# Moving the softmax reciprocals of a second attention from the probabilities to the heads

**Trace summary.** One profiled execution on the slowest core, in us unless ns is written; L12 is line 12 of the kernel. 1 busy time (PEld: TensorE's weight loads), 2 busy tenths in 40 slices (PEclk: granted clock), 3 DMA queues, 4 the chain that ended last, 5 costly groups with the idle time before them and its releaser, 6 DMA issues.

```text
span 208.0 us, 4614 instructions; the slowest of 8 cores (206.8 to 208.0 us)
## 1 busy us (share of the span) xinstructions
PE 197.3 (95%) x1702; PEld 165.2 (79%) x1702; DVE 138.9 (67%) x301; ACT 143.3 (69%) x402; POOL 78.8 (38%) x69
## 2 busy tenths in 40 slices
PE   6999999999999999899999898899999999999994
PEld 6899778878887788788787787799876666778993
DVE  3694597623569989886967866643458988587532
ACT  2687697873668899786966675544649989568661
POOL 2208696576800765663501063400059800012200
PEclk9998899989999999999999999999999999999999
DMA  3899999971200005000002901420231000000001
GB/s 68 251 330 305 337 333 336 338 263 30 74 0 3 0 2 205 0 0 3 0 5 96 287 25 23 77 54 0 44 71 37 0 3 2 3 2 3 0 3 44
DMA packets 5714, 19.01 MB, mean 91 GB/s; under 512 B 1166, under 2 KB 2252, under 8 KB 4540
## 3 DMA queue, kind: packets, MB, share of 16 engines
q1 hardware_dynamic: 5692, 18.72, 30.0%
HBM read 16.93 MB, written 0.23 MB: 83 GB/s over the span
## 4 chain that ended last, share of the span: by engine, by line
PE 67%; DVE 10%; ACT 9%; issue 8%; DMA 2%; POOL 1%; SPq 1%; DVEq 0%; ACTq 0%; POOLq 0%
PE banks L237 13%; PE banks L223 10%; PE banks L228 9%; PE banks L224 9%; PE banks L641 3%; PE banks L819 3%; PE banks L791 3%; PE banks L1143 3%; ACT d_probs L1259 3%; ACT b_probs L883 3%; PE banks L805 2%; DMA wq_raw<-in_wq 2%; PE banks L598 2%; PE banks L628 2%; PE banks L614 2%
## 5 line engine op out<-in xcount | busy, mean ns | idle before, releaser
L883 ACT ACTIVATE b_probs<-banks,b_neg_max 112x375 f32<-112x375 f32 x32 | 18.1, 572 | 3.8 <-DVE b_neg_max L871 3.7
L277 POOL TENSOR_TENSOR ln_rstd<-ln_var_eps,minus_half 112x1 f32<-112x1 f32 (+1 forms) x7 | 4.2, 602 | 41.8 <-DVE ln_var_eps L263 41.7
L237 PE MATMUL banks<-ctxT,wk_hi 128*128 128x378 f32 x60 | 18.8, 368 | 0.3 <-ACT b_probs L883 0.3
L1259 ACT ACTIVATE d_probs<-banks,d_neg_max 112x375 f32<-112x375 f32 x32 | 18.2, 578 | 0.1
L894 DVE TENSOR_SCALAR b_probs<-b_probs,b_rsums 112x375 f32<-112x375 f32 x32 | 17.6, 589 | 0.6
L237 PE MATMUL banks<-wv_hi,ctxT 128*126 128x512 f32 (+1 forms) x54 | 16.6, 367 | 0.0
L1247 DVE TENSOR_REDUCE d_neg_max<-banks 112x2 f32<-112x750 f32 x16 | 15.0, 937 | 1.8 <-PE banks L1143 1.4
L871 DVE TENSOR_REDUCE b_neg_max<-banks 112x2 f32<-112x750 f32 x16 | 14.9, 932 | 0.7 <-PE banks L791 0.2
L843 ACT ACTIVATE b_k_hi<-banks 128x378 fp32r<-128x378 f32 x16 | 7.8, 490 | 8.8 <-PE banks L237 8.8
L237 PE MATMUL banks<-ctxT,wk_lo 128*128 128x378 f32 x40 | 13.5, 337 | 0.0
L819 PE MATMUL banks<-b_probsT,b_v 126*64 126x112 f32 x192 | 12.7, 267 | 0.6 <-ACT b_probsT L904 0.5
(11 more groups left out here) (175 smaller groups left out, 630.6 us busy)
## 6 DMA issues: line engine op xcount, KB each, us to landing
wp_raw<-in_wp SPq DMA_DIRECT2D x1, 2048.0 KB, 23.3
w_raw<-in_w SPq DMA_DIRECT2D x2, 1024.0 KB, 7.5
wk_raw<-in_wk SPq DMA_DIRECT2D x4, 256.0 KB, 6.1
wv_raw<-in_wv SPq DMA_DIRECT2D x2, 512.0 KB, 8.7
wk_raw<-in_wk SPq DMA_DIRECT2D x1, 1024.0 KB, 14.1
wv_raw<-in_wv SPq DMA_DIRECT2D x1, 1024.0 KB, 16.9
wo<-in_wo SPq DMA_DIRECT2D x1, 1024.0 KB, 20.4
wq_raw<-in_wq SPq DMA_DIRECT2D x1, 1024.0 KB, 22.4
```

The source lines that it names most:

```text
L237: ins = nc.tensor.matmul(out, c if turned else w, w if turned else c, start=(i == 0), stop=(i == len(passes) - 1))
L883: nc.scalar.activation(k.b_P[:, 2 * (w % B_BUFS) + j, 0:S], k.bank[2 * p + j][0:N, 0:S], ACT.Exp, bias=k.b_nm[:, p, j:j + 1], accum_out=k. ...
L1259: nc.scalar.activation(k.d_P[:, i % 2, 2 * half + j, 0:S], k.bank[2 * half + j][0:N, 0:S], ACT.Exp, bias=k.d_nm[:, half, j:j + 1], accum_o ...
```

**Timings so far.**

| | before |
|---|---|
| time, median of 2 runs | 211.15 us (210.02 to 212.28) |
| the profiled execution: time | 209.87 us |
| the profiled execution: span of the slowest core | 208.0 us (206.8 to 208.0 over the cores) |
| busy: TensorE matmul, weight load | 197.3 us (95%), 165.2 us (79%) |
| busy: VectorE, ScalarE, GpSimd | 138.9 us (67%), 143.3 us (69%), 78.8 us (38%) |
| chain that ended last | TensorE 67%, VectorE 10%, ScalarE 9%, issue 8% |

**Reference program.**

```python
def _attn(xq, xc, Wq, Wk, Wv, Wo, bo):
    q, k, v = heads(xq @ Wq), heads(xc @ Wk), heads(xc @ Wv)   # 16 heads of 64
    scores = einsum('bnhd,bshd->bhns', q, k) * 64 ** -0.5
    attn = softmax(scores, axis=-1)
    out = einsum('bhns,bshd->bnhd', attn, v).reshape(B, N, 1024)
    return out @ Wo + bo

x = _attn(_ln(x, g1, b1), _ln(x, g1, b1), ...) + x    # first attention
x = _attn(_ln(x, g2, b2), context, ...) + x           # second attention: the change
x = _geglu_ff(_ln(x, g3, b3), ...) + x
...
```

**Patch.** The probabilities are turned and multiplied with the values as they come from the exponential. VectorE still takes the reciprocals of the sums. Ahead of the product with the values, TensorE makes two more matmuls in a step: the reciprocals of a head, repeated over 64 columns as weights, times the identity, so that they stand in bank 6 along the tokens, on the partitions of that head. VectorE copies them to SBUF and multiplies the heads by them into a new tile; the high and low half are made from that tile, the low half later in VectorE's order. Some values of the second batch are made at later steps, GpSimd's addition of a bias row is split in two, and two dummy matmuls at the program's start are dropped.

```diff
     k.ln_st, k.ln_mv, k.ln_rs = stay("ln_stats", [N, B, 6]), stay("ln_mean_var", [N, B, 2]), stay("ln_rstd", [N, B])
     k.ln_ve, k.half = stay("ln_var_eps", [N, B]), stay("minus_half", [N, B])
     k.a_nm, k.a_sm, k.a_rc = [stay(f"a_{n}", [N, 2, 2, 4]) for n in ("neg_max", "sums", "rsums")]
-    k.b_nm, k.b_sm, k.b_rc = [stay(f"b_{n}", [N, 2, 2]) for n in ("neg_max", "sums", "rsums")]
+    k.b_nm, k.b_sm = [stay(f"b_{n}", [N, 2, 2]) for n in ("neg_max", "sums")]
+    k.b_rc = stay("b_rsums", [N, 4, 2])
+    k.b_o, k.b_rT = stay("b_oT", [128, N]), stay("b_rsums_turned", [128, N])
     k.d_nm, k.d_sm, k.d_rc = stay("d_neg_max", [N, 2, 2]), stay("d_sums", [N, B, H]), stay("d_rsums", [N, H])
     k.warm = stay("warm", [1, 2])
 
...
             nc.gpsimd.tensor_copy(hi, raw).then_inc(k.hi_pool, 1)
         lo(w)
 
-    def add_row(r, row):
-
-        for b in range(B):
+    def add_row(r, row, first=0, last=B):
+
+        for b in range(first, last):
             pool.wait_ge(k.ln_normed, B * r + b + 1)
             nc.gpsimd.tensor_tensor(k.x[:, b, :], k.x[:, b, :], k.rows[:, row, :], ALU.add).then_inc(k.x_biased, 1)
 
...
     lo("ctx1", "wo2a", "wo2b")
     lo("wk3", "wv3", "wp0", "wp1", "wp2", "wp3", "wfa", "wfb")
     norm_pool(nc, pool, k, 2, 0)
-    pool.wait_ge(k.b_norm, B_STEPS)
+    pool.wait_ge(k.b_rcp, B_STEPS)
     hi_lo("wq3")
     pool.wait_ge(k.b_av, U * B)
     nc.gpsimd.memset(k.d_P[:, :, :, S:SP].rearrange("p q j n -> p (q j) n"), 0.0).then_inc(k.pad3_set, 1)
+    add_row(2, 2, 0, 1)
     norm_pool(nc, pool, k, 2, 1)
-    add_row(2, 2)
+    add_row(2, 2, 1)
     d_pool_value_biases(nc, pool, k)
     pool.wait_ge(k.ln_lo, 4 * B)
     for b in range(B):
...
 Q_BANK = [6] + [7] * (U - 1)
 AHEAD = 3
 K_BANK = [4, 2, 0, 4, 5] + [2 * ((n - AHEAD + 1) % 2) for n in range(5, B_STEPS)]
-V_STEP = {7: 6, 8: 7, 9: 8, 11: 9, 12: 10, 13: 11}
+V_STEP = {7: 6, 8: 7, 10: 8, 11: 9, 13: 10, 14: 11}
 V_BANK = [1, 3, 1, 2, 3, 0] + [2 * ((w + 1) % 2) + 1 for w in V_STEP]
 
 B_PROJECT = {9: (0, 0, 4), 12: (0, 4, 8), 14: (1, 0, 2), 15: (1, 2, 3), 16: (1, 3, 6), 17: (1, 6, 7), 18: (1, 7, 8)}
...
 
 
 def b_tensor_turn(nc, pe, k, w):
-    pe.wait_ge(k.b_norm, w + 1)
+    pe.wait_ge(k.b_exp, 2 * w + 2)
     if w == 0:
         pe.wait_ge(k.pad2_set, 1)
         pe.wait_ge(k.b_kl_done, 5)
...
     pe.wait_ge(k.b_pt_act, w + 1)
     pe.wait_ge(k.b_pt_dve, w + 1)
     pe.wait_ge(k.b_v_out, 2 * NS * t + NS * (u // 4 + 1))
-    pe.wait_ge(k.b_ol_done, w)
+    pe.wait_ge(k.b_rcp, w + 1)
+    pe.wait_ge(k.b_o_out, w)
+    for j in range(2):
+        nc.tensor.matmul(k.bank[6][64 * j:64 * j + 64, 128:128 + N], k.b_rc[:, w % 4, j:j + 1].to_broadcast([N, DH]),
+                               k.ident[0:N, 0:N], start=True, stop=True, tile_position=(0, 64 * j))
     for s in range(NS):
         for j in range(2):
             h = 2 * u + j
...
                              accum_out=k.b_sm[:, p, j:j + 1]).then_inc(k.b_exp, 1)
 
 
-def b_vector_norm(nc, dve, k, w):
+def b_vector_rsums(nc, dve, k, w):
     p = w % 2
     dve.wait_ge(k.b_exp, 2 * w + 2)
-    nc.vector.reciprocal(k.b_rc[:, p, :], k.b_sm[:, p, :]).then_inc(k.b_rcp, 1)
-    dve.wait_ge(k.b_rcp, w + 1)
-    for j in range(2):
-        at = k.b_P[:, 2 * (w % B_BUFS) + j, 0:S]
-        ins = nc.vector.tensor_scalar(at, at, k.b_rc[:, p, j:j + 1], None, ALU.mult)
-    ins.then_inc(k.b_norm, 1)
+    nc.vector.reciprocal(k.b_rc[:, w % 4, :], k.b_sm[:, p, :]).then_inc(k.b_rcp, 1)
 
 
 def b_scalar_turned(nc, act, k, w):
...
 
 
 def b_scalar_heads(nc, act, k, w):
-    act.wait_ge(k.b_av, w + 1)
-    nc.scalar.activation(k.b_oh[:, w % U, :], k.bank[6][:, 0:N], ACT.Copy).then_inc(k.b_oh_done, 1)
+    act.wait_ge(k.b_o_out, w + 1)
+    nc.scalar.activation(k.b_oh[:, w % U, :], k.b_o[:, :], ACT.Copy).then_inc(k.b_oh_done, 1)
 
 
 def b_vector_heads(nc, dve, k, w):
+    dve.wait_ge(k.b_av, w + 1)
+    nc.vector.tensor_copy(k.b_rT[:, :], k.bank[6][:, 128:128 + N]).then_inc(k.b_rT_out, 1)
+    dve.wait_ge(k.b_rT_out, w + 1)
+    dve.wait_ge(k.b_ol_done, w)
+    nc.vector.tensor_tensor(k.b_o[:, :], k.bank[6][:, 0:N], k.b_rT[:, :], ALU.mult).then_inc(k.b_o_out, 1)
+
+
+def b_vector_heads_lo(nc, dve, k, w):
     dve.wait_ge(k.b_oh_done, w + 1)
-    nc.vector.tensor_tensor(k.b_ol[:, w % U, :], k.bank[6][:, 0:N], f32(k.b_oh[:, w % U, :]), ALU.subtract
+    nc.vector.tensor_tensor(k.b_ol[:, w % U, :], k.b_o[:, :], f32(k.b_oh[:, w % U, :]), ALU.subtract
                             ).then_inc(k.b_ol_done, 1)
 
 
...
 
 def tensor_program(nc, pe, k):
     pe.wait_ge(k.ident_set, 2)
-    keep_clock(nc, k, 7, 9)
+    keep_clock(nc, k, 7, 7)
     for b in range(B):
         norm_turn(nc, pe, k, 0, b)
     keep_clock(nc, k, 7, 4)
...
         if w == B_STEPS - 1:
             b_vector_maxima(nc, dve, k, w)
         if w >= B_STEPS - 2:
-            b_vector_norm(nc, dve, k, w - 1)
+            b_vector_rsums(nc, dve, k, w - 1)
         if w < B_STEPS - 1:
             b_vector_maxima(nc, dve, k, w)
+        if 4 <= w < B_STEPS - 1:
+            b_vector_heads_lo(nc, dve, k, w - 4)
         if 1 <= w < B_STEPS - AHEAD:
             b_vector_keys(nc, dve, k, w + AHEAD)
         if w == 0:
             b_vector_queries(nc, dve, k, 2)
         if 0 < w < B_STEPS - 2:
-            b_vector_norm(nc, dve, k, w - 1)
+            b_vector_rsums(nc, dve, k, w - 1)
         if w >= B_STEPS - 2:
             b_vector_turned(nc, dve, k, w - 2)
         if w >= B_STEPS - 2:
             b_vector_heads(nc, dve, k, w - 3)
+            b_vector_heads_lo(nc, dve, k, w - 3)
         if w == 12:
             add_to_x(nc, dve, k, 1, 0, k.bank[7], k.b_y_mm, 1, B + 1)
         if w == 13:
             norm_stats(nc, dve, k, 2, 0)
         if w == 14:
             norm_apply(nc, dve, k, 2, 0)
-    b_vector_norm(nc, dve, k, B_STEPS - 1)
+    b_vector_rsums(nc, dve, k, B_STEPS - 1)
     b_vector_turned(nc, dve, k, B_STEPS - 2)
     b_vector_heads(nc, dve, k, B_STEPS - 3)
+    b_vector_heads_lo(nc, dve, k, B_STEPS - 3)
     b_vector_turned(nc, dve, k, B_STEPS - 1)
     d_vector_keys(nc, dve, k, 0)
     b_vector_heads(nc, dve, k, B_STEPS - 2)
+    b_vector_heads_lo(nc, dve, k, B_STEPS - 2)
     d_vector_keys(nc, dve, k, 1)
     b_vector_heads(nc, dve, k, B_STEPS - 1)
+    b_vector_heads_lo(nc, dve, k, B_STEPS - 1)
     norm_full(nc, dve, k, 2, 0)
     add_to_x(nc, dve, k, 1, 1, k.bank[7], k.b_y_mm, 2, B + 2)
     norm_stats(nc, dve, k, 2, 1)
```

More of the change, by code:

```diff
@@ L99, in semaphores @@
         "b_v_mm b_v_out b_scores b_max b_exp b_rcp")
[L100 to L103, removed]
+    k.b_o_out, k.b_turned, k.b_pt_act, k.b_pt_dve, k.b_av, k.b_oh_done = sem(
+        "b_o_out b_turned b_pt_act b_pt_dve b_av b_oh_done")
+    k.b_ol_done, k.b_y_mm, k.b_rT_out = sem(
+        "b_ol_done b_y_mm b_rT_out")
     k.c_value_mm, k.c_gate_mm, k.c_gelu, k.c_hidden, k.c_hh, k.c_hl = sem(
```

**Outcome.** Run time went up by 1.8%.

The changed kernel takes 214.66 us (median of 11 runs, 214.03 to 215.91) against 210.59 us before (10 runs). The ratio is 1.0185, with an interval of 1.0148 to 1.0222: slower by almost 2%, and above the predicted range. The medians count every run; the ratios, with 95% intervals, leave out the runs in which one die of the chip was slowed, and so differ a little from the quotient of the medians.

A forecast was written before the change was run, and what follows sets the result against it. The prediction took TensorE to bound the stretch, with matmuls busy 67.11 of 70.00 us from 60 to 130 us. Its terms, -2 + 1.9 + 0.5 - 0.5, sum to about zero: 210.7 us, range 207.8 to 213.2 us.

The forecast's parts named there:

- VectorE gains about 9 us and it isn't the limit: Probability multiplications, 17.6 us of VectorE, go; a copy and a multiplication per step, 8.5 us, come; TensorE is the limit.
- The last heads pass VectorE twice, 0.5 us more, and the shorter way from the exponentials to the turning gives as much back: End of the stage, before the last projection: 0.5 us more through VectorE, about as much returned after the last exponentials.
- The two new matmuls cost 0.12 us a step, 1.9 us in all: Product with the values: twelve matmuls take 0.73 us, so two more add about 0.12 us in each of 16 steps.
- About 2 of TensorE's 2.9 us of idle time go: From 60 to 130 us: turning starts right behind the exponentials, without two multiplications of 1.99 us, saving about 2 us.
- The strongest way to a slower kernel: ScalarE, waiting for heads in program order, held 0.5 us longer in up to 12 full steps, half lost: 214.0 us.
- The shifted values: Values of the second batch made at later steps: taken as nothing.
- The split bias row and the dropped dummy matmuls: GpSimd's bias-row addition split in two and two dummy matmuls dropped at the program's start: taken as nothing.

**Why the prediction was wrong.**

The prediction was 210.7 us, with a range up to 213.2 us, and no change that matters (its terms add up to -0.1 us, which from the 211.15 us of the two runs before would be 211.05 us; no term stands for the other 0.35 us). Measured were 214.66 us, a ratio of 1.0185 (1.0148 to 1.0222). The main cause is the order of the last two steps, 2.3 of 3.7 us lost, and the second is the price of the added matmuls, 1.8 us. From the first scores of the attention to the feed-forward the kernel took 76.4 us instead of 72.7 us (the stage, in what follows). With VectorE's and ScalarE's order of steps 14 and 15 changed it was 74.1 us (ratio 1.0113, 1.0060 to 1.0167), with the added matmuls made in one step of sixteen 74.6 us (ratio 1.0117, 1.0083 to 1.0150), with both 72.4 us (ratio 1.0039, 0.9993 to 1.0085). 72.4 us is 0.3 us less than before the change, and that much is what the rest of the change gained. These ratios were measured on other chips, where the changed kernel itself was not timed; two kernels whose stage is almost as long as its own (76.1 and 76.5 us) had 1.0211 and 1.0227 there.

- **VectorE gains about 9 us and it isn't the limit: held.** VectorE was 9.2 us less busy over the whole span, and the kernel was slower. The copy and the multiplication were taken to last 266 ns each and took 273 and 275 ns.

- **The last heads pass VectorE twice, 0.5 us more, and the shorter way from the exponentials to the turning gives as much back: this is the step that failed.** It counted the added durations and not the queue in which they stand. The wait from the last scores to the last exponentials grew from 3.4 to 5.4 us, and that to the last product with the values from 6.2 to 6.8 us, 2.5 us in place of zero. ScalarE took the heads of step 12 ahead of the exponentials of step 15. That order cost nothing while ScalarE read the heads from PSUM itself: the exponentials started 0.03 us behind their maxima. Once the heads came from VectorE, which in these two steps copies the next turned probabilities ahead of them, ScalarE stood for 2.83 us with the last exponentials behind it, and these started 1.9 us behind their maxima. The Trainium skill says the same of queues: "ScalarE/VectorE/GpSimdE queues are strict FIFO" (PSUM — Partial Sum Buffer, Engine vs sequencer instructions). The trace agrees: the maxima were ready at 119.7 us and the exponentials started at 121.6 us, behind the heads. With both orders turned round the wait for the exponentials was 2.6 us, shorter than before the change, and the two waits together were 9.8 us, where they were 9.65 us before the change and 12.2 us after it. How much of this gain is due to the removed multiplication was not tried by itself.

- **The two new matmuls cost 0.12 us a step, 1.9 us in all: the sum came out near by luck, from a wrong price.** The twelve records of the product with the values were read as twelve matmuls. They are six, each of two records, so two more make four records, and by the same 0.73 us a third of it, 0.24 us. On the chain matmuls and product took 0.92 us instead of 0.73 us, 0.19 us a step or 3.0 us in sixteen. But made in one step only, the matmuls gave just 1.8 us of the stage back. Part of their work had filled gaps: between the first and the last scores TensorE stood idle for 0.5 us with them and for 0.95 us with them left out (medians of the eight cores).

- **About 2 of TensorE's 2.9 us of idle time go: too much, and the second step that failed.** Between the first and the last scores TensorE's idle time fell from 1.8 to 0.5 us, and part of that was filled with the added matmuls. With these left out the steps up to the last scores took 56.6 us against 57.0 us before, so all the rest of the change was worth 0.4 us there, not 2; with the matmuls in, they took 58.1 us. The row behind the 2 us, two multiplications of the probabilities in 1.99 us, was no usual one: one of the two took 1.66 us, while the median is 0.41 us. Then, from the last scores to the last product with the values, TensorE stood idle for 2.0 us, where it had been 0.6 us before the change and was 0.05 us with both orders turned round (these idle times are medians of the eight cores).

- **The strongest way to a slower kernel, ScalarE held in up to 12 full steps and ending at 214.0 us: the right mechanism at the wrong place.** ScalarE was held, for 13.1 us instead of 3.3 us from 60 to 124 us. In the full steps from 72 to 108 us TensorE had no gap all the same; the wait counted behind the last scores, where TensorE runs out of other work. That 214.0 us lies close to the measured time is luck.

- **The shifted values and the table load are no cause that the time shows.** With the values back at their steps the stage took 76.1 us, 0.3 us less, and the ratio was 1.0211 (1.0151 to 1.0271). With the table load and the next attention's keys moved, it took 76.5 us, and the ratio was 1.0227 (1.0186 to 1.0269). The split bias row and the dropped dummy matmuls were not tried by themselves; the time ahead of the first scores was 57.8 us before and 58.15 us after (medians of cores that spread over 1 us), and behind the stage 76.8 and 76.9 us.

**What to carry to other kernels.**

When an operation moves to another engine, read the order of the calls at the end of the loop again: an order that was right while an engine could read its input at once holds up everything behind it when that input comes through another queue. Here ScalarE's longer waits left TensorE without a gap in the full steps from 72 to 108 us, and 1.9 us of such a wait came through in the last one. So price the last steps by who stands behind whom, and not by durations alone. To price a matmul from the profile, count records per matmul of the source first. And before a mean or a row of the chain goes into a sum, hold it against the median of the same instruction.

**What the runs showed of the hardware.**

In seven of the eight kernels an instruction of VectorE that reads only SBUF took much longer than usual when it began inside a low half of weights on GpSimd. In the kernel before, 9 of the 32 multiplications of the probabilities took 0.59 to 1.67 us where the median is 0.41 us, 5.7 us more in all; each began inside such a low half and ended about 0.21 us behind it, on every core. The first of them makes up most of the 1.99 us that the prediction read for two multiplications (timeline of the kernel before; the two are one line):

```profile
67.95 2.37 POOL L417 TENSOR_TENSOR wo_lo<-wo_raw,wo_hi 128x1024 fp32r<-128x1024 f32 x1 [11.01 <-ACT wo_hi L393]
...
68.88 1.99 DVE L894 TENSOR_SCALAR b_probs<-b_probs,b_rsums 112x375 f32<-112x375 f32 x2
```

The change takes these multiplications away and brings in a new case: both inputs of the low half of the heads lie in SBUF now. (The low half before, with one input in PSUM, never took more than 0.28 us.) In the kernel after, one low half took 0.75 to 0.77 us on every core, with a median of 0.27 us, ended 0.13 us behind GpSimd, and stands on the chain of waits behind the last exponentials:

```profile
124.18 2.37 POOL L419 TENSOR_TENSOR wq_lo<-wq_raw,wq_hi 128x1024 fp32r<-128x1024 f32 x1
...
125.92 0.77 DVE L933 TENSOR_TENSOR b_oT_lo<-b_oT,b_oT_hi 128x112 fp32r<-128x112 f32 x1 [0.36 <-ACT b_oT_hi L920]
```

In the kernel with only ScalarE's order changed one took 0.93 us: it started 1.55 us after a 2.35 us instruction of GpSimd and ended 0.13 us behind it. With VectorE's and ScalarE's new order none took more than 0.29 us; with that order and the added matmuls made once, one took 0.65 to 0.78 us, and the stage was at its shortest all the same. So about 0.5 us of the 2.5 us lost in the last steps may be this; no run took it away by itself. Not every overlap slows VectorE: in the kernel after, three low halves that began up to 0.6 us after the start of one of GpSimd's took their usual 0.27 us, and GpSimd's took 0.3 to 0.7 us longer than the others of the same size. By the recorded starts, then, it was the first of the two that waited there. The Trainium skill describes a lock between VectorE instructions with two SBUF inputs and GpSimd instructions that read SBUF, where the second to start is blocked (SBUF — State Buffer, SBUF: two separate sides); the low halves that ended behind GpSimd agree with it.
